# Message sums added to x by an accumulating gather instead of an identity product per edge tile

## The edit

The gathers of x[dst] in the path stage, their index column, the matrix `ident0` and the two identity products per edge tile go, so that `sum0` holds message sums alone. The gather of the node pass now carries an add operation: the DMA adds the rows of `sum0` to the loaded x tile instead of writing over it. Counts of waits are adjusted to that.

```diff
@@ -136,9 +136,8 @@
         x1_lo = nc.alloc_sbuf_tensor_at("x1_lo", [P, KD, P], F32R, offset=same16_at + 4 * KD * D)
         assert 4 * KD * D + 4 * KD * P <= 2 * ET * P
         ident = sb("ident", [P, P], F32)
-        ident0 = sb("ident0", [P, P], F32)
         cols = sb("cols", [P, 9, ET], F32)
-        cols_i = sb("cols_i", [P, 3, ET], I32)
+        cols_i = sb("cols_i", [P, 2, ET], I32)
         noedge = sb("noedge", [P, NT], F32)
         node_row = sb("node_row", [P, NT], I32)
         stat6 = sb("stat6", [P, 2, 6], F32)
@@ -383,10 +382,6 @@
                       allow_small_or_imprecise_dtypes=True).then_inc(S["row_numbers"], 1)
             pool.iota(iota_f, pattern=[[1, P]], base=0, channel_multiplier=0,
                       allow_small_or_imprecise_dtypes=True).then_inc(S["consts"], 1)
-            pool.wait_ge(S["consts"], 5)
-            pool.tensor_copy(ident0[:], ident[:]).then_inc(S["consts"], 1)
-            pool.wait_ge(S["consts"], 6)
-            pool.memset(ident0[0:1, :], 0.0).then_inc(S["consts"], 1)
 
 
             pool.wait_ge(S["flag_ready"], 1)
@@ -415,8 +410,8 @@
             pool.sem_inc(S["edges_final"], 1)
 
 
-            pool.wait_ge(S["cols_ready"], 3)
-            srcc, eidc, dstc = cols_i[:, 0, :], cols_i[:, 1, :], cols_i[:, 2, :]
+            pool.wait_ge(S["cols_ready"], 2)
+            srcc, eidc = cols_i[:, 0, :], cols_i[:, 1, :]
 
             def gather(dest, table, index, at, rows, done, **bounds):
 
@@ -428,10 +423,9 @@
                     gather(x_src[k][:, c * D:(c + 1) * D], x, srcc, g * GT + c, P, group_loaded[k])
                     gather(x_edge[k][:, c * D:(c + 1) * D], edge_attr, eidc, g * GT + c, P, group_loaded[k])
 
-            def row_tile(t, base, table, index):
-
-                if t >= 4 or base:
-                    pool.wait_ge(S["sum_done"], 2 * (base + t - 3))
+            def row_tile(t, table, index):
+
+                pool.wait_ge(S["sum_done"], 2 * (ET + t - 3))
                 gather(ring[:, t % 4, :], table, index, t, P, rows_loaded[t % 4])
 
             def zero_group(g):
@@ -445,10 +439,6 @@
             load_group(0, 0)
             load_group(1, 1)
             zero_group(1)
-            pool.wait_ge(S["cols_psum"], 1)
-            for t in range(4):
-                row_tile(t, 0, x, dstc)
-
 
             pool.wait_ge(S["hot_made"], 1)
             pool.tensor_tensor(hot_tile[:, 1], hot_tile[:, 0], over(8, NT), ALU.mult).then_inc(S["hot_made"], 1)
@@ -458,8 +448,6 @@
             pool.memset(acc[:, 0, :], 0.0).then_inc(S["acc_zeroed"], 1)
             pool.memset(acc[:, 1, :], 0.0).then_inc(S["acc_zeroed"], 1)
             for g in range(NG):
-                for t in range(g * GT if g else 4, (g + 1) * GT):
-                    row_tile(t, 0, x, dstc)
                 if g + 2 < NG:
                     pool.wait_ge(S["path_done"], GT * (g + 1))
                     load_group(g + 2, g % 2)
@@ -475,7 +463,7 @@
                     n, slot, use, rows = tile(i, j + 4)
                     pool.wait_ge(x_loaded[slot], 16 * use + 16)
                     gather(ring[0:rows, slot, :], sum0, node_row, n, rows, x_patched[slot],
-                           bounds_check=ET * P - 1, oob_is_err=False)
+                           bounds_check=ET * P - 1, oob_is_err=False, compute_op=ALU.add)
                 if exists(i, j - 3):
                     n, slot, use, rows = tile(i, j - 3)
                     add_squares(n, (j - 3) % 2, rows)
@@ -499,7 +487,7 @@
             pool.wait_ge(S["xT_psum"], NT)
 
             for t in range(ET):
-                row_tile(t, ET, z_d, srcc)
+                row_tile(t, z_d, srcc)
 
 
             for k in range(4):
@@ -517,7 +505,7 @@
         def _(pe):
 
             pe.wait_ge(S["prep_v"], 3)
-            pe.wait_ge(S["consts"], 7)
+            pe.wait_ge(S["consts"], 5)
             pe.matmul(p_misc[0:1, 0:1], flag_f[0:ET, 0:1], ones[0:ET, 0:1], start=True, stop=True).then_inc(S["flag_sum"], 1)
 
             pe.wait_ge(S["rows_ready"], 1)
@@ -553,17 +541,14 @@
                         pe.wait_ge(S["carry0"], 2 if base else 1)
                     else:
                         pe.wait_ge(S["carry_ready"], 2 * (base + t) - 1 + h - (2 if base else 0))
-                    pe.matmul(p_edge(j, h), same[:, j % 2, :], rows[h], start=bool(base), stop=True).then_inc(S["sum_done"], 1)
+                    pe.matmul(p_edge(j, h), same[:, j % 2, :], rows[h], start=True, stop=True).then_inc(S["sum_done"], 1)
 
             def bank_free(t, base):
                 if base or not isinstance(t, int) or t >= 2:
                     pe.wait_ge(S["sum_out"], base + t - 1)
 
-            def sum_tile(t, j, rows, use):
+            def sum_tile(t, j, rows):
                 bank_free(t, 0)
-                pe.wait_ge(rows_loaded[j % 4], 16 * use + 16)
-                for h in range(2):
-                    pe.matmul(p_edge(j, h), ident0[:], ring[:, j % 4, halves[h]], start=True, stop=False)
                 same_products(t, j, 0, rows)
 
             def msg_halves(at):
@@ -581,10 +566,10 @@
                             mm = pe.transpose(p_w[k][:, c * P:(c + 1) * P], wload[:, c, k * P:(k + 1) * P], ident[:])
                         mm.then_inc(S["wt_psum"], 1)
                 for j in range(0 if a else 4):
-                    sum_tile(j, j, msg_halves(j * D), 0)
+                    sum_tile(j, j, msg_halves(j * D))
                 with pe.Fori(0 if a else 1, GT // 2) as c:
                     for j in range(4):
-                        sum_tile(4 * c + (2 * GT * a + j), j, msg_halves(c * (4 * D) + j * D), c + 2 * GT * a // 4)
+                        sum_tile(4 * c + (2 * GT * a + j), j, msg_halves(c * (4 * D) + j * D))
 
 
             def node_products(i, j):
@@ -620,7 +605,7 @@
 
             def edge_sum(i, j):
                 bank_free(4 * i + j, ET)
-                pe.wait_ge(rows_loaded[j % 4], 16 * (ET // 4 + i + j // 4) + 16)
+                pe.wait_ge(rows_loaded[j % 4], 16 * (i + j // 4) + 16)
                 same_products(4 * i + j, j, ET, [ring[:, j % 4, halves[h]] for h in range(2)])
                 if not isinstance(i, int) or j >= 3:
                     add_squares(4 * i + j - 3, j - 3)
@@ -803,7 +788,7 @@
             def edge_acts(i, j):
                 t = 4 * i + j
                 if not isinstance(i, int) or 0 < j < ET:
-                    act.wait_ge(rows_loaded[j % 4], 16 * (ET // 4 + i + j // 4) + 16)
+                    act.wait_ge(rows_loaded[j % 4], 16 * (i + j // 4) + 16)
                     carry(t, j, ET, [ring[0:1, j % 4, halves[h]] for h in range(2)])
                 if isinstance(i, int) and j == 3:
                     act.wait_ge(S["same_back"], 16)
@@ -886,7 +871,7 @@
 
 
             dve.wait_ge(S["edges_final"], 1)
-            dve.wait_ge(S["consts"], 7)
+            dve.wait_ge(S["consts"], 5)
             dve.wait_ge(S["row_numbers"], 2)
             dve.tensor_copy(rows_f[:, 1, 0:P], rows_i[:, 1, 0:P]).then_inc(S["rows_v"], 1)
             dve.tensor_copy(rows_f[:, 2, 0:P], rows_i[:, 2, 0:P]).then_inc(S["rows_v"], 1)
@@ -913,7 +898,6 @@
             link(dve.tensor_copy(cols[:].rearrange("p a t -> p (a t)"), p_misc[:, 0:9 * ET]), "prep_v")
             dve.tensor_copy(cols_i[:, 0, :], cols[:, 1, :]).then_inc(S["cols_ready"], 1)
             dve.tensor_copy(cols_i[:, 1, :], cols[:, 2, :]).then_inc(S["cols_ready"], 1)
-            dve.tensor_copy(cols_i[:, 2, :], cols[:, 7, :]).then_inc(S["cols_ready"], 1)
 
 
             dve.tensor_tensor(hot_place, lane_numbers(P), over(4, P), ALU.is_equal).then_inc(S["hot_ready"], 1)
@@ -1066,7 +1050,7 @@
             node_steps(dve, node_vec, 3, 2)
 
 
-            dve.wait_ge(rows_loaded[0], 16 * (ET // 4 + 1))
+            dve.wait_ge(rows_loaded[0], 16)
             dve.memset(ring[0:1, 0, :], 0.0).then_inc(S["carry0"], 1)
 
             def edge_vec(i, j):
```

## The program it belongs to

```python
N, E, D = 10000, 5000, 512          # nodes, edges, features; dst is sorted; 64 paths, 16 segments of 32
def message_sums(x, edge_attr, coeffs, src, dst, paths):
    x1 = x[src].reshape(-1, 16, 32); x2 = edge_attr.reshape(-1, 16, 32)
    i1, i2, i3 = paths[:, 0], paths[:, 1], paths[:, 2]
    contrib = coeffs[None, :, None] * x1[:, i1, :] * x2[:, i2, :]
    edge_out = zeros((E, 16, 32)).at[:, i3, :].add(contrib)
    return zeros((N, D)).at[dst].add(edge_out.reshape(-1, D))

x = layernorm(x + message_sums(x, edge_attr, coeffs, src, dst, paths))
agg = segment_sum(x[src], dst, N)
h = where(indegree > 0, agg, x)
h = relu(h @ W.T + b)
h = batchnorm(h) * gamma + beta     # over the nodes
x = layernorm(x + h)
```

## The kernel as it stood

| what | before |
|---|---|
| median of 3 runs | 1001.48 us (1000.96 to 1002.56) |
| profiled execution | span 999.7 us (the profile gives this span as that execution's own time) |
| VectorE busy | 750.5 us, 75% |
| TensorE busy (matmul) | 652.7 us, 65% |
| GpSimd busy | 485.4 us, 49% |
| ScalarE busy | 408.7 us, 41% |
| chain that ended last | PE 25%, issue 24%, DMA 22%, DVE 12% |
| DMA | 188.34 MB, mean 188 GB/s |

### Its profile

One profiled execution on the slowest core, in us unless ns is written; L12 is line 12 of the kernel. 1 busy time (PEld: TensorE's weight loads), 2 busy tenths in 40 slices (PEclk: granted clock), 3 DMA queues, 4 the chain that ended last, 5 costly groups with the idle time before them and its releaser, 6 DMA issues.

```text
span 999.7 us, 14034 instructions
## 1 busy us (share of the span) xinstructions
PE 652.7 (65%) x2374; PEld 410.2 (41%) x2374; DVE 750.5 (75%) x1646; ACT 408.7 (41%) x919; POOL 485.4 (49%) x424
## 2 busy tenths in 40 slices
PE   0000472062070076887888888988599989999998
PEld 0000251051060065666666666766455543333332
DVE  6368887878878804988898988889477856777775
ACT  2000031042050054666666666666377723444444
POOL 5879127437330022656556555556555471444440
PEclk9999997576576596999998998899799999999999
DMA  4673028247251064666666666665488856888885
GB/s 179 192 196 105 0 85 242 83 127 231 63 163 47 0 219 152 225 214 213 211 229 200 212 229 208 210 214 185 140 258 276 264 184 222 275 269 277 275 269 195
DMA packets 94693, 188.34 MB, mean 188 GB/s; under 512 B 16586, under 2 KB 16792, under 8 KB 94286
## 3 DMA queue, kind: packets, MB, share of 16 engines
q1 hardware_dynamic: 69326, 129.97, 38.1%
q0 software_dynamic: 25344, 58.14, 21.0%
HBM read 129.12 MB, written 83.72 MB: 213 GB/s over the span
## 4 chain that ended last, share of the span: by engine, by line
PE 25%; issue 24%; DMA 22%; DVE 12%; DVEq 9%; POOL 4%; ACT 3%; SPq 2%; ACTq 0%; POOLq 0%
DMA ring<-sum,node_row 8%; DMA ring<-in_x 7%; DVE arena L973 4%; POOL arena L423 3%; DMA ring<-z_d,cols_i 3%; DVE arena L962 3%; DVEq L970 3%; PE p_t L692 2%; PE p_sum L692 2%; DMA ring<-x_d 2%; DVEq L973 2%; DVE stat L1010 2%; PE p_t L664 2%; PE p_z L692 2%; PE p_sum L664 2%
## 5 line engine op out<-in xcount | busy, mean ns | idle before, releaser
L973 DVE SCALAR_TENSOR_TENSOR arena<-arena 128x320 f32 x256 | 145.0, 566 | 66.7 <-issue 45.0
L423 POOL DMA_INDIRECT ring<-sum,node_row x79 | 88.6, 1121 | 144.5 <-DMA ring<-in_x 120.3
L962 DVE TENSOR_TENSOR arena<-arena 128x320 f32 x260 | 131.5, 506 | 0.6
L612 PE MATMUL p_z<-W_hi,x_hi 128*128 128x512 f32 (+1 forms) x316 | 131.9, 417 | 0.0
L613 PE MATMUL p_z<-W_lo,x_hi 128*128 128x512 f32 (+1 forms) x316 | 131.4, 416 | 0.0
L423 POOL DMA_INDIRECT arena<-sum,node_row x79 | 78.7, 996 | 108.3 <-DVE arena L1125 90.4
L790 ACT ACTIVATE stdv<-mv,epsc 128x1 f32<-128x1 f32 (+1 forms) x158 | 46.4, 294 | 196.1 <-DVE mv L1014 196.1
L609 PE MATMUL p_z<-W_hi,x_lo 128*128 128x512 f32 (+1 forms) x316 | 96.2, 428 | 45.5 <-DVE x_lo L1033 45.0
L423 POOL DMA_INDIRECT ring<-in_x,cols_i x40 | 43.8, 1095 | 156.6 <-PE p_t L556 135.3
L487 POOL TENSOR_TENSOR acc<-acc,sq 128x512 f32<-128x512 f32 (+1 forms) x79 | 102.2, 1294 | 18.8 <-ACT sq L794 16.4
L1061 DVE SCALAR_TENSOR_TENSOR acc<-arena,noedge,acc 128x512 f32<-128x512 f32 (+1 forms) x79 | 95.1, 1203 | 11.4 <-DVE stat L1010 3.3
(11 more groups left out here) (176 smaller groups left out, 1478.6 us busy)
## 6 DMA issues: line engine op xcount, KB each, us to landing
ring<-in_x SPq DMA_DIRECT2D x78, 256.0 KB, 3.1
x_d<-ring SPq DMA_DIRECT2D x78, 256.0 KB, 2.9
z_d<-arena SPq DMA_DIRECT2D x78, 256.0 KB, 2.2
ring<-x_d SPq DMA_DIRECT2D x78, 256.0 KB, 3.4
sum<-ring SPq DMA_DIRECT2D x60, 256.0 KB, 3.9
out<-xT SPq DMA_DIRECT2D x26, 256.0 KB, 2.7
out<-WT SPq DMA_DIRECT2D x26, 256.0 KB, 2.7
out<-acc SPq DMA_DIRECT2D x26, 256.0 KB, 2.7
```

The source lines that it names most:

```text
L423: pool.indirect_dma_start(dest, None, table, bass.IndirectOffsetOnAxis(index[0:rows, at:at + 1], 0), **bounds).then_inc(done, 16)
L612: pe.matmul(p_z[k][0:rows, :], x1_hi[:, k, c, 0:rows], W_hi[:, c, :], start=False, stop=False)
L962: dve.tensor_tensor(to, to, prod[j % 4].rearrange("p (t s) -> p t s", s=EXT), ALU.add).then_inc(S["path_step"], 1)
L973: dve.scalar_tensor_tensor(prod[j % 4].rearrange("p (t s) -> p t s", s=EXT), part(x_src[k], at[3 * j]), coef[:, bass.ds(q * U + j, 1)], pa ...
```

## Expected

It took VectorE to bound the path stage, stores the drain, and a three-tile loop through the gather the node pass. 1001.5 - 3 (path stage) + 8 (gather) = 1006 us, 80% range 995 to 1040.

## Measured

Run time went up by 3.1%.

The changed kernel takes 1031.57 us (median of 4, 1029.16 to 1035.58) against 1002.02 us before: a ratio of 1.0307 (95% interval 1.0269 to 1.0346), so 3.1% slower. The profiled execution, the slowest of the four, has a span of 1033.8 us.

The account below looks back on a forecast made before the run.

Parts of the forecast that it names:

- the sum: Whole kernel: 1001.5 us, less 3 us in the path stage, plus 8 us in the node pass, gives 1006 us.
- Nearly all of the removed work is off the path: Path stage: VectorE sets the pace, so 25.3 us of TensorE and 43.8 us of GpSimd go almost wholly off the path.
- The drain returns 1 to 3 us, as the stores set the pace: Last ten edge tiles, 349 to 375 us: two store buffers set the pace, identity products return only 1 to 3 us.
- The gather lies in a loop of three tiles, so that a microsecond costs 26: Node pass: load, gather, statistics, product copy close a loop; each microsecond of gather latency costs 26 us over 79 tiles.
- My estimate is 0.3 us more of latency, which gives 8 us: Node pass: the adding gather takes 0.3 us longer, a small part of 3.85 us, costing 8 us.
- If the add is free, the time is 998 us: Node pass gather: add free in the transfer, only the drain changes, 998 us; chance of faster by over 0.2%: 0.34.
- the other side: The faster outcome, argued from a free add in the node pass's gather: 998 us; chance of faster by over 0.2%: 0.34.

Follow-up runs that it names:

- the path half alone: The changed kernel with the add taken off the node pass's gather, so message sums overwrite x: 1002.82 us, ratio 0.9981 to the kernel before.

## Afterwards

### Why the direction was right and the size too small

**The main cause.** The adding gather lands 1.1 us later than the plain one (4.8 against 3.7 us), and it stands in a closed loop of load, gather, statistics and product copy that turns once in three tiles. Turns of three tiles took 12.2 us in the mean before and 13.7 us after. With the add alone taken off again (which leaves out x for the nodes that have an edge) the kernel took 1002.82 us against 1031.57, and its node pass 342.8 us against 381.6. That a delay at this place costs is shown by a run that kept the plain gather and put 0.54 us ahead of it: it was 18.3 us slower. Two fills of the same length behind the gather made the kernel not slower but 44.6 us faster, and GpSimd waits for x loads for 75.3 of 240 us in the changed kernel, so its longer occupation does not explain the loss. With the x load issued ahead of the product store, which opens the loop, the kernel took 969.21 us with the add and 956.61 without: the add costs 12.6 us there instead of 28.8.

**The forecast as a whole.** It was 4.5 us slower, with a chance of 0.52 for slower; measured were 29.6 us. The range of 995 to 1040 us holds the time because it was wide to that side, and the sum did not lead to it.

**"Nearly all of the removed work is off the path": right.** TensorE lost 80 identity products and GpSimd 40 gathers of x[dst], and the path stage on VectorE kept its pace (571 ns a product against 566).

**"The drain returns 1 to 3 us, as the stores set the pace": too small in the trace.** The node pass began 5.5 us sooner. The step took the store's time of before as given; without the gathers and the identity products the stores landed in 2.0 us at the median instead of 3.0, and ScalarE waited 1.5 us for them instead of 4.9. In the times the path half alone was within 0.2% of before (ratio 0.9981, 0.9945 to 1.0016).

**"The gather lies in a loop of three tiles, so that a microsecond costs 26": right.** A turn of three tiles grew by 1.5 us in the mean. At 26 us each, 1.1 us give 29 us, and the medians with and without the add differ by 28.8 us (the profiled executions, the slowest of four and the fastest of ten, by 37.9). The run with 0.54 us put ahead of the gather measured 34 us for a microsecond, with an uncertainty that includes 26. Two things the sum did not have. The load of x landed 0.3 us later too (3.3 against 3.0 us). And a loop can spread over more tiles: with the 0.54 us ahead of the gather most turns spanned four, with TensorE's products in them, some at half clock (0.43 us instead of 0.23 for a matmul). In the changed kernel TensorE's granted clock from 400 to 640 us fell as well, from 0.96 to 0.87, but its products make up only 8% of the chain of waits there, against 11% before.

**"My estimate is 0.3 us more of latency, which gives 8 us": this term was mis-sized.** It was 1.1 us. The 0.3 us were taken as a small part of 3.85 us, and no row priced them. Half of the growth is the instruction: GpSimd took 1666 ns for the adding gather against 1121. The other 0.5 us came behind it. Put in at 1.1 us, the same sum gives 1001.5 - 3 + 29 = 1027 us, against 1031.57 measured.

**"If the add is free, the time is 998 us": the other side did not come.** The add was not free. The run without it gives what a free add would have made of the time: 1002.82 us, where the kernel before took 1005.36 in the same round (ratio 0.9981, 0.9945 to 1.0016).

**Left open.** In the order with the load ahead of the product store, the add still cost 12.6 us. GpSimd's longer instruction and the slower product stores are both seen there, and no run tells them apart. Nor does one show why the loads of x landed 0.3 us later.

### What to carry to other kernels

A gather that adds in flight saves instructions of other engines, not time on its own queue: it must be priced by when its data land, and by where it stands. Here the saved work was off the path and the longer gather was in a loop that turned once in three tiles, so 1.1 us became some 30. Before such a trade, look for what holds the load ahead of the gather: here a store in program order held it, and moving the load ahead of that store was worth 62 us with the adding gather and 46 us with the plain one, more than the whole change cost.

### What the runs showed of the hardware that was not expected

The adding form of the indirect transfer takes GpSimd longer to issue: 1543 ns at least and 1563 at the median in the node pass, against 992 and 1018 for the plain form, with the same rows. It also moves them in more packets: GpSimd's queue, which carries nothing but these gathers from 400 to 640 us, had 7344 packets for 52 gathers, or 141 each, against 4687 for 59, or 79 each, at 0.10 MB a gather in both. The packets under 512 B in that stretch went from 5091 to 7203. The two other kernels with the add had 142 and 143 packets a gather, and those without it 79 to 80. The Trainium skill, "DMA: Bandwidth & Descriptors", section "SDMA does more than copy", tells of an add that is done inline with the data stream; no run here shows where it is done, and the half of the cost that lies in GpSimd's instruction is not in the stream. The queue from 400 to 640 us (packets, MB, share of 16 engines), before and then after, and the rows of the two forms (columns: nanoseconds least, median, most; first and last start), before and then after:

```profile
q0 software_dynamic: 4687, 6.03, 9.7%
```

```profile
q0 software_dynamic: 7344, 5.34, 15.5%
```

```profile
L423 POOL DMA_INDIRECT ring<-sum,node_row x79: 992/1018/1525, 376.3 to 693.9; - x79
```

```profile
L418 POOL DMA_INDIRECT ring<-sum,node_row x79: 1543/1563/2084, 370.8 to 726.9; - x79
```

Less expected still was that 0.5 us of idle work on GpSimd, put behind the gather, made the kernel 44.6 us faster. VectorE's row sum took 767 ns there and 1275 without. The timeline of the changed kernel shows such a meeting (start us, us):

```profile
471.18 2.47 DVE L1045 SCALAR_TENSOR_TENSOR acc<-arena,noedge,acc 128x512 f32<-128x512 f32 x1
471.29 1.80 POOL L475 TENSOR_TENSOR acc<-acc,sq 128x512 f32<-128x512 f32 x1
473.57 0.17 DVE L998 BATCH_NORM_AGGREGATE mv<-stat 128x2 f32<-128x6 f32 x1
```

The row sum that takes 0.75 us by itself ends only when GpSimd's addition has ended, and the variance behind it waits as long. The Trainium skill, "SBUF — State Buffer", section "Who interferes with whom", states that a VectorE instruction with two SBUF inputs contends with a GpSimd instruction that reads SBUF, and not with one that only writes it. The trace agrees with both: the addition of squares reads SBUF, and the row sum beside it took 2.47 us. The fills of a scratch tile only write, and with them behind the plain gather the row sum beside them took 0.75 us:

```profile
450.89 0.75 DVE L1056 SCALAR_TENSOR_TENSOR acc<-arena,noedge,acc 128x512 f32<-128x512 f32 x1 [0.30 <-DVE stat L1005]
451.18 0.48 POOL L467 MEMSET idle<- 128x128 f32 x2
```
